# Gated cross-attention with routed experts: four expert tiles planned early and begun among the attention's last half-steps

### Which function is being tuned?

```python
x = x + tanh(g_xattn[0]) * xattn(layernorm(x), ctx_1024, ctx_1024, Wq, bq, ..., Wo, bo)
x = x + tanh(g_ffn[0])   * ffn(layernorm(x), w_router, w1, b1, w2, b2)
# x: 4 x 1024 tokens of 256; ctx: 77 keys a batch
# xattn: 16 heads of 16; softmax of abs(q @ k.T / 4); concat @ Wo.T + bo

def ffn(xf):                                   # 8 experts, the best 2 of each token
    probs = softmax(xf @ w_router)
    topk_w, topk_idx = top_k(probs, 2)
    weights = sum(topk_w[..., None] * one_hot(topk_idx, 8), axis=1)
    h = gelu(einsum('te,ieh->tih', xf, w1) + b1)      # hidden 1024
    out = einsum('tih,ihe->tie', h, w2) + b2
    return sum(out * weights[..., None], axis=1)
```

### What does the change do?

Attention and experts become one block (`main_phase`). The counts are read once more after ten pairs, and `plan_early` makes four full tiles of them in the odd half-step of pair 14; the plan at the end covers the other 35 and leaves out the rows that the four have taken. The last half-steps are written out by hand on every engine, with parts of tiles 0 and 1 between them. The experts' buffers are views of the attention's buffers (`hid` on the weights' stage, `h_hi` on `prob`, `h_lo` on the values, `b2_b` on keys and queries, `y` on `prob_t`), and the experts' PSUM banks are laid anew. The loop over tiles starts at 6, not 4, and tile 7 is the first to wait for the writes of the pad rows, not tile 4. All else of the attention and of a tile is as before, moved into small functions.

```diff
+EARLY_TILES = 4
+EARLY_PAIRS = 10
+LATE_TILES = MAX_TILES - EARLY_TILES
-LOOP_TILES = range(4, MAX_TILES - 3 - (MAX_TILES - 3) % 2)
-FULL_TILES_LOADED = 4
+LOOP_TILES = range(6, MAX_TILES - 3 - (MAX_TILES - 3) % 2)
+FULL_TILES_LOADED = 7
...
+        def expert(eng, tile):
+            if isinstance(tile, int) and tile < EARLY_TILES:
+                eng.wait_ge(early_plan, EARLY_OPS)
+            elif isinstance(tile, int) and tile == EARLY_TILES:
+                eng.wait_ge(plan, PLAN_OPS)
+            return eng.value_load(k.expert_of[0:1, bass.ds(tile, 1)], min_val=0, max_val=E - 1)
...
             def _(sp):
                 pipeline(even, odd)
+                sp.wait_ge(early_plan, EARLY_OPS)
+                sp.wait_ge(q_ps, PAIRS)
+                for i in range(ROWS_HELD):
+                    sp.wait_ge(scat[i], 64 * len(range(i, EARLY_PAIRS, ROWS_HELD)))
+                load_rows(sp, k, routed, 0, 0)
+                even(PAIRS)
+                odd(PAIRS)
+                sp.wait_ge(score_ps, 4 * TILES)
+                sp.dma_start(b2_b.rearrange("p e d -> p (e d)"),
+                             t["L0_ffn_b2"].rearrange("e d -> (e d)").partition_broadcast(P)).then_inc(b2_ld, 16)
...
+                even(PAIRS + 1)
+                sp.wait_ge(wo_ps, PAIRS)
+                load_rows(sp, k, routed, 1, 1)
+                even(PAIRS + 2)
+                load_tile(2, 0)
+                load_tile(3, 1)
...
+                tile_pipeline(sp, step, EARLY_TILES - 2)
...
             def _(act):
                 pipeline(even, odd, 0)
+                even(PAIRS)
+                high_rows(0)
+                odd(PAIRS)
+                e = expert(act, 0)
+                act.wait_ge(w_lo, 2 * PAIRS)
+                gelu(0, e, 0)
+                copy_attention(PAIRS - 1)
+                gelu(0, e, 1)
+                route_exp(PAIRS - 3)
+                normalise_row(PAIRS - 2)
+                gelu(0, e, 2)
+                copy_rows(PAIRS - 2)
+                high_rows(1)
+                gelu(0, e, 3)
+                normalise_row(PAIRS - 1)
+                e = expert(act, 1)
+                gelu(1, e, 0)
+                route_exp(PAIRS - 2)
+                gelu(1, e, 1)
+                copy_rows(PAIRS - 1)
+                gelu(1, e, 2)
+                gelu(1, e, 3)
+                route_exp(PAIRS - 1)
+                high_rows(2)
+                tile_pipeline(act, step, 2)
...
             def _(dve):
                 def odd(j):
+                    if j - 4 == EARLY_PAIRS:
+                        plan_early()
...
                 pipeline(even, odd)
+                even(PAIRS)
+                low_rows(0)
+                odd(PAIRS)
+                choose(PAIRS - 3)
...
+                split_hidden(0, 0, 0)
+                place_rows(PAIRS - 3)
+                shares(PAIRS - 3)
+                split_hidden(0, 0, 1)
+                add_attention(PAIRS - 1)
+                low_rows(1)
+                route(PAIRS - 2, 1)
+                choose(PAIRS - 2)
+                split_hidden(0, 0, 2)
+                place_rows(PAIRS - 2)
+                shares(PAIRS - 2)
+                split_hidden(0, 0, 3)
+                split_hidden(1, 1, 0)
+                route(PAIRS - 1, 1)
+                choose(PAIRS - 1)
+                split_hidden(1, 1, 1)
+                place_rows(PAIRS - 1)
+                shares(PAIRS - 1)
+                split_hidden(1, 1, 2)
+                split_hidden(1, 1, 3)
+                low_rows(2)
...
+                finish_rows(0, 0, 0)
+                tile_pipeline(dve, step, 2)
...
             def _(pe):
                 pipeline(even, odd, 0)
+                even(PAIRS)
+                turn_tile(0, 0, 0)
+                first, second = expert(pe, 0), expert(pe, 1)
+                odd(PAIRS)
+                pe.wait_ge(pt_sb, 3 * TILES)
+                first_layer(0, first, 0)
+                turn_attention(PAIRS - 1)
+                first_layer(0, first, 1)
+                ranks(PAIRS - 3)
+                project_attention(PAIRS - 1)
+                first_layer(0, first, 2)
+                turn_rows(PAIRS - 2)
+                pe.wait_ge(attn_sb, TILES)
+                first_layer(0, first, 3)
+                turn_tile(1, 0, 1)
+                router_logits(PAIRS - 2)
+                first_layer(1, second, 0)
+                first_layer(1, second, 1)
+                turn_rows(PAIRS - 1)
+                ranks(PAIRS - 2)
+                first_layer(1, second, 2)
+                router_logits(PAIRS - 1)
+                first_layer(1, second, 3)
+                turn_tile(2, 1, 0)
+                pe.wait_ge(x2_sb, PAIRS)
+                second_layer(0, first, 0, 0)
+                ranks(PAIRS - 1)
+                second_layer(0, first, 0, 1)
                 pe.wait_ge(places, PLACE_OPS * PAIRS)
                 pe.matmul(ROUTE[:, 0:E], k.ones[:], k.seen[:], start=True, stop=True).then_inc(count_ps, 1)
+                pe.wait_ge(x2t_sb, PAIRS)
+                tile_pipeline(pe, step, 2)
```

More of the change, by code:

```diff
@@ L149, in pipeline @@
 def pipeline(even, odd, first=-2):
-    for j in range(first, PAIRS + 4):
+    for j in range(first, PAIRS):
         even(j)
@@ L437, in _, with tile_exists, tile_pipeline, main_phase @@
                 mm.then_inc(k.q_ps, 1)
-def attention_phase(nc, t, k, out, routed):
+LOOP_TILES = range(6, MAX_TILES - 3 - (MAX_TILES - 3) % 2)
+FULL_TILES_LOADED = 7
+assert EARLY_TILES <= FULL_TILES_LOADED <= min(FULL_TILES, LOOP_TILES.start + 2)
+def tile_exists(tile):
+    return not isinstance(tile, int) or 0 <= tile < MAX_TILES
+def tile_pipeline(eng, step, first):
+    for s in range(first, LOOP_TILES.start):
+        step(s // 2, s % 2)
+    with eng.Fori(LOOP_TILES.start // 2, LOOP_TILES.stop // 2) as m:
+        for par in range(2):
+            step(m, par)
+    for s in range(LOOP_TILES.stop, MAX_TILES + 2):
+        step(s // 2, s % 2)
+def main_phase(nc, t, k, out, routed):
     S, T, V = k.banks[:, 0:4], k.banks[:, 4:7], k.banks[:, 7]
@@ L518, in attention_phase @@
         PLACE_OPS = 5
-        count_ps, plan_consts, plan = (sem(n) for n in ("count_ps", "plan_consts", "plan"))
-        PLAN_OPS = 20
+        count_ps, plan_consts, plan, early_plan = (sem(n) for n in ("count_ps", "plan_consts", "plan", "early_plan"))
+        PLAN_OPS = 21
+        EARLY_OPS = 15
+        b2_ld = sem("b2_ld")
+        x_row, row_ld = k.x_row, k.row_ld
+        added = [sem(f"added{i}") for i in range(2)]
+        xt_done, x_hi_sb, x_lo_sb = sem("xt_done"), sem("x_hi_sb"), sem("x_lo_sb")
+        hid_ps, hid_sb, h_hi_sb, h_lo_sb = (sem(n) for n in ("hid_ps", "hid_sb", "h_hi_sb", "h_lo_sb"))
+        y_ps, y_bias, y_sb, meta_sb = (sem(n) for n in ("y_ps", "y_bias", "y_sb", "meta_sb"))
+        def expert(eng, tile):
[4 more added lines that the diff above has]
+            return eng.value_load(k.expert_of[0:1, bass.ds(tile, 1)], min_val=0, max_val=E - 1)
         def halves(j):
@@ L552, in odd, with load_tile, step @@
                         sp.dma_start(x_res[:, (j - 1) % 2], x_rows[j - 1]).then_inc(x_res_ld[(j - 1) % 2], 16)
+                def load_tile(j, pj):
+                    ready(sp, xt_done, j - 2)
+                    ready(sp, meta_sb, j - 2)
+                    load_rows(sp, k, routed, j, pj)
+                def step(m, par):
+                    j, mj, pj = item(m, par, 2)
+                    if isinstance(j, int) and j == FULL_TILES_LOADED:
+                        sp.wait_ge(k.pads, 16 * (E + 1))
+                    if tile_exists(j):
+                        load_tile(j, pj)
+                    if isinstance(j, int) and j == EARLY_TILES:
+                        for e in range(E):
+                            at = sp.value_load(k.pad_at[0:1, e:e + 1], min_val=0, max_val=E * REGION - SLOTS)
+                            sp.dma_start(routed[bass.ds(at, SLOTS), :].rearrange("(t p) r -> p t r", p=P),
+                                         k.pad_rows[:]).then_inc(k.pads, 16)
                 place_values(sp, k, value_pieces()[EARLY_PIECES:LATE_PIECES], k.v_placed[0])
                 pipeline(even, odd)
+                sp.wait_ge(early_plan, EARLY_OPS)
[8 more added lines that the diff above has]
+                             t["L0_ffn_b2"].rearrange("e d -> (e d)").partition_broadcast(P)).then_inc(b2_ld, 16)
                 sp.dma_start(routed[E * REGION:ROUTED, :].rearrange("(t p) r -> p t r", p=P),
                              k.pad_rows[:]).then_inc(k.pads, 16)
-                for i in range(2):
-                    sp.wait_ge(x2_st[i], 16 * PAIRS // 2)
+                even(PAIRS + 1)
[4 more added lines that the diff above has]
+                load_tile(3, 1)
                 for i in range(ROWS_HELD):
@@ L618, in odd, with copy_meta, step @@
                                 row[:, held, tile], None).then_inc(scat[held], 16)
-                pipeline(even, odd)
+                def copy_meta(j, mj, pj):
```

(228 more changed lines are left out.)

351 lines of the change are left out of this document (111 added, 240 removed).

### Where does the old version spend its time?

The page is one execution under the profiler, slowest core; times in us unless marked ns, Lnnn a source line. Parts: engine busy times, 40 slices in busy tenths (PEclk is TensorE's granted clock), DMA queues, the critical chain, the costliest instruction groups (busy, mean ns, idle before and its releaser), DMA issues.

```text
span 764.7 us, 21347 instructions
## 1 busy us (share of the span) xinstructions
PE 692.7 (91%) x6686; PEld 624.3 (82%) x6687; DVE 483.2 (63%) x1231; ACT 335.9 (44%) x696; POOL 312.1 (41%) x423
## 2 busy tenths in 40 slices
PE   4459999999999984389999999999999999999993
PEld 3349999999999983279989998999899989998982
DVE  5347878888887764356655665566556655665551
ACT  2136777777877742134423342334333433343330
POOL 5322366777677466203322332233223322332233
PEclk9669999999999996599999999999999999999997
DMA  3143354554545332533323232323232323332322
GB/s 108 16 127 130 108 171 142 159 161 168 166 142 166 119 136 78 161 102 44 56 44 56 42 54 44 55 42 55 44 55 42 55 44 55 42 55 44 56 30 28
DMA packets 57398, 65.02 MB, mean 85 GB/s; under 512 B 8853, under 2 KB 53054, under 8 KB 57217
## 3 DMA queue, kind: packets, MB, share of 16 engines
q1 hardware_dynamic: 42585, 45.08, 19.9%
q0 software_dynamic: 14656, 19.21, 15.3%
q10 hardware_dynamic: 104, 0.04, 0.0%
HBM read 38.34 MB, written 25.54 MB: 84 GB/s over the span
## 4 chain that ended last, share of the span: by engine, by line
PE 56%; issue 1%; DMA 1%; POOL 1%; DVE 1%; ACT 0%; POOLq 0%; SPq 0%; ACTq 0%; DVEq 0%
PE banks L1272 27%; PE banks L1296 26%; PE banks L1284 2%; POOL routed L616 1%; DMA out_dram<-y,meta 0%; DMA x_row<-routed 0%; DMA routed<-row,pos 0%; POOL out_dram L1185 0%; PE banks L1089 0%; DVE x_lo L1238 0%; POOLq L526 0%; PE banks L1020 0%; SPq L1311 0%; POOL rstd L578 0%; DVE h_lo L1233 0%
## 5 line engine op out<-in xcount | busy, mean ns | idle before, releaser
L1209 ACT ACTIVATE hid<-banks,bias_t 128x256 f32<-128x256 f32 x312 | 130.8, 470 | 268.1 <-PE banks L1272 268.1
L1185 POOL DMA_INDIRECT out_dram<-y,meta x78 | 123.1, 1578 | 218.9 <-DVE y L1253 204.0
L1272 PE MATMUL banks<-x_hi,w_hi 128*128 128x256 f16 x624 | 171.6, 275 | 4.0 <-DVE x_lo L1238 4.0
L1272 PE MATMUL banks<-x_lo,w_hi 128*128 128x256 f16 x624 | 171.5, 275 | 0.0
L1272 PE MATMUL banks<-x_hi,w_lo 128*128 128x256 f16 x624 | 171.5, 275 | 0.0
L1296 PE MATMUL banks<-w_hi,h_lo 128*128 x624 | 170.1, 273 | 0.0
L1296 PE MATMUL banks<-w_lo,h_hi 128*128 x624 | 170.1, 273 | 0.0
L1296 PE MATMUL banks<-w_hi,h_hi 128*128 x624 | 170.1, 273 | 0.0
L1249 DVE SCALAR_TENSOR_TENSOR y<-banks,b_b 128x256 f32<-128x256 f32 x78 | 32.8, 421 | 124.6 <-PE banks L1296 124.6
L1233 DVE TENSOR_TENSOR h_lo<-hid,h_hi 128x512 f16<-128x512 f32 x156 | 108.0, 692 | 5.4
L1231 DVE CAST h_hi<-hid 128x512 f16<-128x512 f32 x156 | 66.8, 428 | 32.4 <-ACT hid L1209 29.5
(11 more groups left out here) (188 smaller groups left out, 1066.3 us busy)
## 6 DMA issues: line engine op xcount, KB each, us to landing
stage<-in_L_ffn_w_dram SPq DMA_DIRECT2D x32, 512.0 KB, 3.9
x_row<-routed SPq DMA_DIRECT2D x39, 265.0 KB, 2.8
x_in<-in_x_dram SPq DMA_DIRECT2D x16, 256.0 KB, 3.5
x_res<-in_x_dram SPq DMA_DIRECT2D x16, 256.0 KB, 3.8
out_dram<-x_res SPq DMA_DIRECT2D x16, 256.0 KB, 2.7
routed<-pad_rows SPq DMA_DIRECT2D x9, 265.0 KB, 4.5
out_dram<-y,meta POOLq DMA_INDIRECT x78, 3.8
routed<-row,pos POOLq DMA_INDIRECT x64, 2.9
```

Source lines behind the costliest of these rows:

```text
L1185: pool.indirect_dma_start(out[:, :], bass.IndirectOffsetOnAxis(ap=meta[:, pj, b, E:E + 1].bitcast(U32), axis=0), y[:, pj, b], None, comput ...
L1209: ins = act.activation(hid[:, c], S[:, q, c % PER * SLOTS:(c % PER + 1) * SLOTS], ACT.Gelu_apprx_tanh, bias=k.bias_t[:, bass.ds(e * HC + c ...
L1272: mm = pe.matmul(S[:, q, c % PER * SLOTS:(c % PER + 1) * SLOTS], w[:, bass.ds(e, 1), i, c * P:(c + 1) * P].rearrange("p a n -> p (a n)"), ...
```

### How long did it take before?

| | |
|---|---|
| time, median of 3 runs | 765.94 us (764.95 to 766.75) |
| profiled execution: its own time | 766.44 us |
| profiled execution: span of the trace | 764.7 us |
| TensorE (PE) busy | 692.7 us, 91% of the span |
| VectorE, ScalarE, GpSimd busy | 483.2, 335.9, 312.1 us |
| mean granted TensorE clock | 0.952 |

### Did it help?

Run time went down by 3.0%.

The changed kernel takes 743.13 us (median of 8 runs, 741.39 to 744.98) against 765.98 us before (8 runs, 764.06 to 769.31): a ratio of 0.9697, 95% interval 0.9678 to 0.9716, or 22.9 us. The two traces' spans, 741.4 and 764.7 us, differ by 23.3 us.

What follows compares the result with a forecast made beforehand. It took the last pairs' chain from attention through router to routed rows, which leaves TensorE waiting, as the bound where the change acts. At most 34 us won, less 9 and 2, gives 23 us: 743 us, between 735 and 752 us.

Steps and rivals of the forecast that it cites:

- The most that can be won, 34 us: In the drain from 281 to 331.5 us, 50.5 us less some 16.5 us of remaining work: at most 34 us won.
- 9 us of waits: Allowance for TensorE's in-order waits, ScalarE's table loads and the plan ahead of tile 2's splits on VectorE: 9 us not won.
- 2 us for the early plan: Allowance for the early plan, put into a half-step of the attention where TensorE is packed: 2 us not won.
- the sum of 11 us for what is not won: Waits of 9 us plus 2 us for the early plan, taken from 34 us to leave a 23 us gain.
- Table loads of 1.28 us, up to 8 us on ScalarE: ScalarE alternates Gelu and Exp three times in the drain; each change may cost a 1.28 us load, up to 8 us.
- The plan ahead of tile 2's splits: VectorE does the plan, some 5.5 us before the change, ahead of tile 2's splits; counted within the 9 us of waits.
- The strongest other side: Table loads and in-order queues stretch the drain, the early plan delays the softmax: all 34 us eaten, about 768 us.

### Why was the prediction right?

It forecast 743 us, and 743.13 us were measured. The main cause of the gain is the one it named: TensorE stood idle while the last pairs went through router and scatter and the first tile was loaded (12.4 us of one wait alone), and the change fills that time with tile work. With all tile work moved behind the plan again, and everything else of the change kept, the kernel took 767.78 us, the whole gain lost. With the rows loaded early but no layer between the router's steps it took 750.9 us: about 16 us come from tiles that do not wait for the plan, about 8 from the layers between the router's steps.

- **The most that can be won, 34 us.** It was the stretch from 281 us to tile 1's first layer, 50.5 us, less 11 us of drain work and 5.4 us for a first layer, both at full clock. Measured: from 281.4 us to tile 2's first layer the changed kernel takes 33.1 us, of which 5.7 us are waits, 1.7 us lower clock (3.5 us at half speed) and 15.7 us three layers of 5.24 us; 10.0 us are left as drain work. Before, the same way took 61.1 us; less 25.7 us of work that is 35.4 us. The term was right to some 1.5 us.
- **9 us of waits.** Measured: 1.24 us before the last projection, 0.40 us for tile 1's rows, 0.61 us for its low half, 2.01 us before the last router logits, 1.43 us for tile 2's low half and 2.70 us for tile 3's: 8.4 us. The size was right, and three of the places were named outright; tile 3's was named by its cause, the plan on VectorE. Of the last router steps it was not the transposes that stood but the logits behind them, and tile 2's low half was not named.
- **The lower clock after a wait had no term.** It cost 1.7 us behind the wait of 2.01 us and 1.84 us behind that of 2.70 us.
- **2 us for the early plan.** Nothing was seen: TensorE begins the last values at 278.99 us with it and at 279.00 us without, and in four more traces with it between 277.86 and 279.85 us. This 2 us too many and the clock's 3.5 us too few nearly cancel, and so the sum of 11 us for what is not won came out at 11.9 us; the most that can be won, 1.4 us larger than forecast, takes up that 0.9 us. That part of the exactness is luck.
- **Table loads of 1.28 us, up to 8 us on ScalarE.** There were seven, 9.0 us of ScalarE's time, where the kernel before had one in this stretch. With an identity in place of the last three pairs' exponential six were gone, 7.7 us, but TensorE came to tile 2's first layer only 3.7 us sooner, 2.0 us of a wait and 1.7 us of lower clock behind it: the other loads fell into time in which TensorE had work. The Trainium skill's page "ScalarE: Activation LUTs", section "What ACT_TABLE_LOAD costs", gives about 1283 ns for the load and about 1380 ns more for a drain at each switch to another set. The load agrees with the trace, 1.28 us; the further time does not show: the Exp starts 1.29 us after its load does, and the load 0.02 us after the Gelu before it ended.
- **The plan ahead of tile 2's splits.** The place was right: the plan ended at 320.45 us on VectorE, the splits and tile 3's low half came behind it, and tile 3 waited 2.70 us. No run took the plan alone away from there. With tile 3's low half put ahead of tile 2's splits this wait was gone, but the kernel took 743.19 us, since tile 4's rows, whose load hangs on tile 0's addition to the output, came 4.14 us late instead.
- **The strongest other side,** a drain stretched by table loads and in-order queues until nothing is won (768 us), did not come about: the queues cost 8.4 us of TensorE's time and the lower clock behind them 3.5 us, not 34.

### What carries over to other kernels?

Where a stage can only begin when a whole count is known, look for the part of its work that a partial count already fixes (here four full tiles from ten of sixteen pairs), and let it cover the last scatter, the plan and the first load; here that was worth twice as much as weaving matmuls between the router's steps (some 16 us against 8). Size such a change by the work that must remain at full clock and by the waits of each in-order queue, and leave room for a lower clock behind a wait of TensorE: here it cost 1.7 us behind a wait of 2.01 us and 1.84 us behind one of 2.70 us. Before one removes the last wait, see whether a second chain ends at nearly the same point: here one did, and the repair of the first was worth nothing.

### What did the runs show of the hardware?

A short wait cost TensorE more than itself: after the wait of 2.01 us that ended at 303.23 us the matmuls went on at full speed until 305.1 us, then ran at 1.2 GHz until 308.6 us (granted clock 0.66 from 305 to 310 us), and in the kernel without the last three pairs' exponential, which lacks this wait, the slow stretch was absent. After waits of 1.24 and 1.43 us no such stretch followed. The length of the wait alone does not decide it: behind a wait of 2.46 us tile 1's first layer took 5.41 us at a granted clock of 1.00 in the kernel before, but 7.08 us at 0.76 in the kernel with the rows loaded early and all layers behind the router. Why is open. Changing between Gelu and Exp cost ScalarE 1.28 us each way and no visible time beside it.
